# Block attention with VectorE transposes and a value product in strips of 32 rows

### What does this kernel compute?

```python
def _sparse_attention(x, src, dst, wq, bq, wk, bk, wv, bv, wo, bo):
    q = (x @ wq + bq).reshape(N, H, Dh) * Dh ** (-0.5)      # H = 4, Dh = 128
    k = (x @ wk + bk).reshape(N, H, Dh)
    v = (x @ wv + bv).reshape(N, H, Dh)
    scores = jnp.einsum('ehd,ehd->eh', q[src], k[dst])
    smax = jax.ops.segment_max(scores, src, num_segments=N)
    ex = jnp.exp(scores - smax[src])
    denom = jax.ops.segment_sum(ex, src, num_segments=N)
    attn = ex / denom[src]
    out = jax.ops.segment_sum(attn[:, :, None] * v[dst], src, num_segments=N)
    return out.reshape(N, D) @ wo + bo

for i in range(NUM_BLOCKS):
    y = _cond_layer_norm(x, cond, s1_w[i], s1_b[i], b1_w[i], b1_b[i])
    x = x + _sparse_attention(y, ...)
    y = _cond_layer_norm(x, cond, s2_w[i], s2_b[i], b2_w[i], b2_b[i])
    x = x + (relu(y @ m_w1[i] + m_b1[i]) @ m_w2[i] + m_b2[i])
```

### What does the change do?

All sixteen block heads get a new pipeline. The transposes leave TensorE: VectorE turns 32x32 blocks of each normalized tile in SBUF (`turn3`), into a buffer shared by two heads in alternating layouts. The division moves to ScalarE (`divide3`). The value product becomes ten chunks of 16 strip matmuls a head, four for each block of 32 value rows, each on its own 32 of the 128 rows and into its own PSUM bank; it runs one head late. Chunks are taken in pairs in the odd score steps of the second and third head, and singly in the fourth; the fourth head's own ten chunks follow by themselves. For this the values go through DRAM and are loaded back four times, once for each 32 rows. The masks are loaded tile by tile into three slots in every head. The projections of the next head are cut into pieces of one PSUM bank, one in each score step.

```diff
+            def scores(b, h, t):
+                n = b * HEADS + h
+                q, k = qk[n % 2][:, 0, :], qk[n % 2][:, 1, :]
...
+                pe.wait_ge(shifted, G3 + T * n + t)
+                for c0, w0 in COLS:
+                    mm = pe.matmul(psA[0:TP, c0:c0 + w0], q[:, TP * t:TP * (t + 1)], k[:, c0:c0 + w0], start=True, stop=True)
+                mm.then_inc(raw_ready, 1)
+
+            def chunk(n, c):
+
+                if c == 0:
+                    pe.wait_ge(turned, G3 + T * (n + 1))
+                    pe.wait_ge(acc_taken, A3 + 4 * n)
+                if c % 4 == 0:
+                    pe.wait_ge(values_in, 64 * (3 * n + c // 4 + 1))
+                p = turned_at(n)
+                for k in range(4):
+                    block = 4 * c + k
+                    rows = min(32, N - 32 * block)
+                    for a_ in range(4):
+                        w = STRIP[a_]
+                        mm = pe.matmul(strip_ps[a_][:, 0:T * w], values4[32 * a_:32 * a_ + rows, block, :],
+                                       p[32 * a_:32 * a_ + rows, :, c, 32 * k:32 * k + w], start=(block == 0), stop=(block == NK - 1))
+                mm.then_inc(chunk_used, 1)
...
                 for h in range(HEADS):
...
+                    n = b * HEADS + h
+                    for t in range(T):
+                        scores(b, h, t)
+                        if h == HEADS - 1 and t:
+                            chunk(n - 1, t - 1)
+                        elif h and t % 2:
+                            chunk(n - 1, t - 1)
+                            chunk(n - 1, t)
+                        piece(b, h, t)
+                last = b * HEADS + HEADS - 1
+                chunk(last - 1, T - 1)
+                pe.wait_ge(shifted, G3 + T * (last + 1))
+                condition_tile(2 * b + 1, 0)
+                for c in range(T):
+                    chunk(last, c)
```

VectorE, ScalarE and the DMA queue:

```diff
+            def shift3(i):
+                dve.wait_ge(raw_ready, G3 + i + 1)
+                dve.wait_ge(m_in[i % 3], mask_loaded(i))
+                if i >= 2:
+                    dve.wait_ge(turned, G3 + i - 1)
+                settle(dve)
+                dve.tensor_tensor_reduce(strip_p[i % 2][0:TP, 0:N], psA[0:TP, 0:N], mask_slot[i % 3][0:TP, :], -1.0, NO_ROW,
+                                         ALU.add, ALU.min, own(shift2, i)).then_inc(shifted, 1)
+
+            def recip3(i):
+                dve.wait_ge(exped, G3 + i + 1)
+                dve.reciprocal(own(inv2, i), own(den2, i)).then_inc(inv_step, 1)
+
+            def turn3(i):
+
+                n, t = divmod(i, T)
+                dve.wait_ge(prob_ready, P3 + i + 1)
+                at_least(dve, chunk_used, T * (n - 1) + t + 1 if n else 0)
+                dve.transpose(turned_at(n, t), strip_p[i % 2].rearrange("p (c x) -> p c x", x=128)).then_inc(turned, 1)
...
+                        i = T * n + t
+                        shift3(i)
+                        if t or h:
+                            turn3(i - 1)
+                        recip3(i)
+                        if t == 0 and h >= 2:
+                            take_strips(n - 2)
+                        what, c = piece_of(h, t)
+                        if what == "v":
+                            take_values(n, c)
+                        if what == "k":
+                            copy_k(n + 1, COLS[c][0], COLS[c][1], piece_ps[:, 0:COLS[c][1]], 1)
...
+            def exponent3(i):
+                p = strip_p[i % 2][0:TP, 0:N]
+                act.wait_ge(shifted, G3 + i + 1)
+                act.activation(p, p, ACT.Exp, bias=own(shift2, i), scale=-1.0, accum_out=own(den2, i)).then_inc(exped, 1)
+
+            def divide3(i):
+                p = strip_p[i % 2][0:TP, 0:N]
+                act.wait_ge(inv_step, I3 + i + 1)
+                act.activation(p, p, ACT.Copy, scale=own(inv2, i)).then_inc(prob_ready, 1)
...
+            def mask_load(i):
+                s = m_in[i % 3]
+                sp.wait_ge(s, mask_loaded(i - 3))
+                sp.dma_start(mask_slot[i % 3][0:112, :], mask_dram[i % T][0:112]).then_inc(s, 16)
+                sp.dma_start(mask_slot[i % 3][112:TP, :], mask_dram[i % T][112:TP]).then_inc(s, 16)
...
+            def values_load(n, p):
+                sp.wait_ge(value_out, 16 * (3 * n + p + 1))
...
+                for a_ in range(4):
+                    sp.dma_start(values4[32 * a_:32 * (a_ + 1), k0:k1, :],
+                                 value_dram[32 * k0:32 * k1, :].rearrange("(k p) d -> p k d", p=32)).then_inc(values_in, 16)
```

More of the change, by code:

```diff
@@ L48 @@
 R = 3
-PARTS = {3: (0, (0, 1, 2, 3)), 4: (0, (4, 5, 6)), 5: (0, (7, 8, 9)),
-         6: (1, (0, 1, 2, 3)), 7: (1, (4, 5, 6)), 8: (1, (7, 8, 9)), 9: (2, (0, 1, 2, 3))}
+NP = 1280
+NK = NP // 32
+STRIP = (32, 32, 32, TP - 96)
 VALUE_TILES = ((0, 1, 2, 3), (4, 5, 6, 7), (8, 9))
@@ L178, in program @@
         cond_h = OT[0:16, FC - 1, :]
+        turned_p = MP[:, 0:T * NP]
+        strip_p = [MP[:, T * NP + NP * i:T * NP + NP * (i + 1)] for i in range(2)]
+        qk = [QK, MP[:, 12 * NP:12 * NP + 2 * N].rearrange("p (a n) -> p a n", a=2)]
+        values4 = MP[:, 12 * NP + 2 * N:16 * NP + 2 * N].rearrange("p (k d) -> p k d", d=DH)
+        mask_slot = [OT[:, 2, :], OT[:, 3, :], MP[:, 16 * NP + 2 * N:16 * NP + 3 * N]]
         angle, turns = condT[:, :], VH[0:64, 0:N]
@@ L237, in program @@
         arow_in = [sem(f"arow_in{i}") for i in range(2)]
-        recip1, eye1, inv_ready, inv_taken, layer_w_in = (sem(n) for n in ("recip1", "eye1", "inv_ready", "inv_taken", "layer_w_in"))
+        eye1, inv_ready, inv_taken, layer_w_in = (sem(n) for n in ("eye1", "inv_ready", "inv_taken", "layer_w_in"))
         bias_in, bias_added, skip_ready, skip_added = (
@@ L254, in program @@
         var_ready, std_ready, rstd_ready, y_turned, y_placed = (sem(n) for n in ("var_ready", "std_ready", "rstd_ready", "y_turned", "y_placed"))
-        cond_w_in, bo_in, mb_in = sem("cond_w_in"), sem("bo_in"), sem("mb_in")
+        cond_w_in, bias3_in = sem("cond_w_in"), sem("bias3_in")
+        chunk_used, value_out, values_in, pads_cleared = (sem(n) for n in ("chunk_used", "value_out", "values_in", "pads_cleared"))
         x3_added, x_normed = sem("x3_added"), sem("x_normed")
@@ L324, in freed, with turned_at, piece_of, mask_loaded @@
             return max(j for j in range(per) if j % R == i) - per + 1
-        def group_of(t):
-            return next(k for k, (first, n) in enumerate(GROUPS) if first <= t < first + n)
+        def turned_at(n, t=None):
+            major, minor = (("c", "t"), ("t", "c"))[n % 2]
+            v = turned_p.rearrange(f"p ({major} {minor} x) -> p t c x", t=T, x=128)
+            return v if t is None else v[:, t]
+        def piece_of(h, t):
+            if t < 3:
+                return "v", t
+            if t < 9 and h + 1 < HEADS:
+                return "qk"[(t - 3) // 3], (t - 3) % 3
+            return None, 0
+        def mask_loaded(i):
+            return 64 + 32 * (i // 3 + 1)
         block = ctx.enter_context(nc.Block())
@@ L427, in attention_weights @@
                     sp.wait_ge(proj_ready, proj_at(b - 1, 1) + T)
+                    for i in range(3):
+                        mask_load(b * HEADS * T + i)
                 else:
@@ L468, in _, with value_store @@
             attention_weights(0)
+            def mask_load(i):
[3 more added lines that the diff above has]
+                sp.dma_start(mask_slot[i % 3][112:TP, :], mask_dram[i % T][112:TP]).then_inc(s, 16)
+            def value_store(n, p):
+                sp.wait_ge(v_done, 3 * n + p + 1)
+                if n:
+                    sp.wait_ge(values_in, 64 * (3 * n + p - 2))
+                tiles = VALUE_TILES[p]
+                rows = value_dram[128 * tiles[0]:128 * (tiles[-1] + 1), :]
+                sp.dma_start(rows.rearrange("(t p) d -> p t d", p=128), vh[:, tiles[0]:tiles[-1] + 1, :]).then_inc(value_out, 16)
+            def values_load(n, p):
+                sp.wait_ge(value_out, 16 * (3 * n + p + 1))
+                at_least(sp, values_in, 64 * (3 * n + p))
+                if n:
+                    sp.wait_ge(chunk_used, T * (n - 1) + (4, 8, T)[p])
+                k0, k1 = 4 * VALUE_TILES[p][0], 4 * (VALUE_TILES[p][-1] + 1)
+                for a_ in range(4):
+                    sp.dma_start(values4[32 * a_:32 * (a_ + 1), k0:k1, :],
+                                 value_dram[32 * k0:32 * k1, :].rearrange("(k p) d -> p k d", p=32)).then_inc(values_in, 16)
             for t in range(T):
@@ L474, in _ @@
                     sp.wait_ge(agg_ready, T)
-                    for j in range(T):
-                        m_rows(j, mask_dram, 64)
+                    for i in range(3):
+                        mask_load(i)
             sp.wait_ge(bias_added, T)
@@ L482, in _ @@
                     sp.wait_ge(v_done, b * 3 * HEADS)
-                sp.dma_start(bias3[0:TP, :], a["bo"][b].partition_broadcast(TP)).then_inc(bo_in, 16)
```

(173 more changed lines are left out.)

83 lines of the change are left out of this document (26 added, 57 removed).

### What did one profiled run look like?

The page is one execution under the profiler, slowest core; times in us unless marked ns, Lnnn a source line. Parts: engine busy times, 40 slices in busy tenths (PEclk is TensorE's granted clock), DMA queues, the critical chain, the costliest instruction groups (busy, mean ns, idle before and its releaser), DMA issues.

```text
span 3066.0 us, 34319 instructions
## 1 busy us (share of the span) xinstructions
PE 2856.8 (93%) x13533; PEld 1811.3 (59%) x13533; DVE 1539.9 (50%) x2874; ACT 1057.7 (34%) x1426; POOL 114.7 (4%) x96
## 2 busy tenths in 40 slices
PE   8989999988786799999999999999999999999999
PEld 5778444477665345666544666644666644666644
DVE  8773868468886354333434333444334444333354
ACT  2233544257776312323311333311333311333221
POOL 0000000010000001000001000011000010100010
PEclk9989999989998999999999999999999999999999
DMA  5244111010204003001000000001000101000101
GB/s 167 66 140 107 69 55 67 30 35 18 61 21 124 14 27 100 1 1 41 1 29 25 1 1 28 15 15 39 1 1 5 38 15 35 4 1 1 42 1 67
DMA packets 50063, 115.28 MB, mean 38 GB/s; under 512 B 18017, under 2 KB 18272, under 8 KB 47484
## 3 DMA queue, kind: packets, MB, share of 16 engines
q1 hardware_dynamic: 49097, 112.07, 12.0%
q10 hardware_dynamic: 816, 1.12, 0.1%
HBM read 89.22 MB, written 23.95 MB: 37 GB/s over the span
## 4 chain that ended last, share of the span: by engine, by line
PE 90%; DVE 5%; ACT 3%; issue 1%; DMA 0%; DVEq 0%; ACTq 0%
PE psA L1703 12%; PE psA L1657 8%; PE psC L1339 6%; PE psD L1339 6%; PE psC L1642 5%; PE psD L1642 5%; PE psB L1332 4%; PE psB L1478 3%; PE psB L1431 3%; PE psA L1431 3%; DVE PT L906 3%; PE psC L1729 3%; PE psA L1621 3%; PE psC L1750 2%; PE psD L1750 2%; PE psC L1431 2%
## 5 line engine op out<-in xcount | busy, mean ns | idle before, releaser
L1703 PE MATMUL psA<-QK 128*125 128x512 f32 (+1 forms) x960 | 369.5, 519 | 65.3 <-DVE cols L906 58.7
L906 DVE CUSTOM_DVE_ANT_0 PT<-psA,M 125x1250 f32<-125x1250 f32 x160 | 233.6, 1460 | 325.6 <-PE psA L1703 325.6
L587 ACT ACTIVATE PT<-psB 125x1250 f32<-125x1250 f32 x160 | 195.0, 1219 | 537.3 <-PE psB L1332 505.9
L1703 PEld LDWEIGHTS psA<-QK 128*125 128x125 f32 x960 | 172.7, 187 | 254.0 <-issue 163.6
L577 ACT ACTIVATE PT<-PT,cols 125x1250 f32<-125x1250 f32 x170 | 225.6, 1327 | 208.2 <-DVE cols L906 207.3
L1657 PE MATMUL psA<-XT,WS 128*128 128x512 f32 (+1 forms) x672 | 245.6, 521 | 7.2 <-DVE PT L1167 6.2
L1332 PE MATMUL psB<-ident_sb,PT 125*125 125x125 f32 x1700 | 216.2, 274 | 13.6 <-DVE PT L917 7.6
L1332 PEld LDWEIGHTS psB<-ident_sb,PT 125*125 125x125 f32 x1700 | 212.4, 190 | 20.2 <-issue 12.7
L1657 PEld LDWEIGHTS psA<-XT,WS 128*128 128x128 f32 x672 | 128.3, 192 | 123.5 <-issue 115.3
L1339 PE MATMUL psC<-PT,VH 125*128 125x375 f32 (+1 forms) x640 | 179.4, 426 | 0.0
L1339 PE MATMUL psD<-PT,VH 125*128 125x375 f32 (+1 forms) x640 | 179.2, 426 | 0.0
(11 more groups left out here) (293 smaller groups left out, 4379.1 us busy)
## 6 DMA issues: line engine op xcount, KB each, us to landing
PT<-in_spline_w SPq DMA_DIRECT2D x18, 1024.0 KB, 4.8
WS<-in_m_w SPq DMA_DIRECT2D x8, 1024.0 KB, 5.3
count_t_dram<-PT SPq DMA_DIRECT2D x10, 546.9 KB
count_dram<-PT SPq DMA_DIRECT2D x10, 546.9 KB
mask_dram<-M SPq DMA_DIRECT2D x10, 546.9 KB
M<-count_t_dram SPq DMA_DIRECT2D x10, 546.9 KB
M<-count_dram SPq DMA_DIRECT2D x10, 546.9 KB
M<-mask_dram SPq DMA_DIRECT2D x10, 546.9 KB
```

Source lines behind the costliest of these rows:

```text
L587: act.activation(pt[0:TP, k % 2, :, c:c + TP], blocks_B[0:TP, :, 0:TP], ACT.Copy).then_inc(placed, 1)
L906: dve.tensor_tensor_reduce(slot(i), source, M[0:TP, i % T, :], -1.0, NO_ROW, ALU.add, ALU.min, own(shift2, i)).then_inc(shifted, 1)
L1703: mm = pe.matmul(psA[0:TP, c0:c0 + w0], QK[:, 0, TP * t:TP * (t + 1)], QK[:, 1, c0:c0 + w0], start=True, stop=True)
```

### How fast was the old version?

| | |
|---|---|
| median of 3 runs | 3062.49 us (3062.42 to 3067.16) |
| the profiled execution | 3067.89 us, span 3066.0 us, mean granted clock 0.982 |
| TensorE matmul busy | 2856.8 us, 93% |
| TensorE weight loads busy (they overlap matmuls) | 1811.3 us, 59% |
| VectorE busy | 1539.9 us, 50% |
| ScalarE busy | 1057.7 us, 34% |
| DMA | 115.28 MB, mean 38 GB/s |
| chain that ended last | TensorE 90%, VectorE 5%, ScalarE 3%, issue 1% |

### What happened to the run time?

Run time went down by 5.6%.

The changed kernel takes 2893.2 us (median of 4 runs, 2889.26 to 2895.18), the kernel before, in the same rounds, 3064.8 us. The ratio is 0.9437, with a 95% interval of 0.9421 to 0.9454: 171.6 us less.

What follows compares the result with a forecast made beforehand. The prediction took TensorE to bound the block attention. From 3062 us it took 203 us for transposes and added 10 us of net costs, giving 2869, called 2865 us, with a range of 2805 to 2970.

Steps and rivals of the forecast that it cites:

- TensorE sets the time in the block attention: Block attention: TensorE is busy in 93% of the span, and waits in a score step are short, 0.65 us.
- The transposes were priced at 203 us: Sixteen heads: taking 1600 of 1700 transposes off TensorE saves 216.2 x 1600/1700 = 203 us.
- Four strip matmuls run side by side: Value product: four matmuls on 32 rows each run together, so the product keeps its price of 358.6 us.
- The costlier course: Value product: strips don't fully overlap, 0.127 us each, 5120 take 650 us, kernel about 3155 us; chance of slower 0.11.
- VectorE and ScalarE take the work without reaching TensorE's step: Heads: VectorE turns 32x32 blocks, ScalarE loses a 1.22 us copy but takes the division; neither should reach TensorE's step.
- Waits that go were set against new costs, and 10 us were charged on top: Block attention: vanishing waits cancel against switches, first head's short steps, last head's lone value product and loads; 10 us more charged.
- going from full matmuls to strips and back: Block attention: about twenty switches a block at an estimated 0.2 to 0.4 us each, 16 to 32 us in all.
- Loads of masks and values were expected to cost a few us in the last head: Last head: masks and four value copies, close to 10 MB a head, plus three weight loads cost a few us of waiting.

### Why the prediction held, and where its sum was off

The kernel was forecast at 2865 us (2805 to 2970) and took 2893.2 us, 171.6 us less than before. The direction and the mechanism were right. The main term was too large.

**TensorE sets the time in the block attention.** Right. With 1600 transposes that nothing reads put back on TensorE, the changed kernel took 3039.65 us, 146.4 us more. This is the main cause of the outcome: TensorE no longer turns the probabilities, and it was the engine that everything waited for. By the starts of its matmuls the transposes held it for 45.7 us of each block's 319.2 us of attention; the attention now takes 275.5 us, 43.7 us less.

**The transposes were priced at 203 us.** This is the term that was mis-sized. They were taken at their group's busy time, 216.2 us for 1700, or 0.127 us each. A tile's ten transposes last 1.25 us in the timeline, but where the next matmul waits for nothing it starts 1.09 us after the first of them: the end of one matmul lies over the start of the next. 28 of a block's 40 tiles were of that kind, and 12 stood ahead of a wait and had the full 1.25 us. That makes 183 us for the 160 tiles, 8 us of it in ends that nothing overlapped, so the term was 20 us too large, or 29 us by the 1.09 us alone. The forecast was 28 us too low. The rest is small: 4 us of rounding down in the forecast's own sum, 2 us by which the kernel before was slower in the rounds of the comparison, and stretches outside the attention that differ by some 4 us. By the same trace the net of waits and new costs, below, was 2 us smaller than charged.

**Four strip matmuls run side by side.** Right. The prediction took this from two 17-row matmuls that start 0.01 us apart. In the changed kernel four 32-row strips start within 0.02 us, and a round of four follows every 0.27 us. With two of the four left out nothing changed where the strips stand between full matmuls: a pair of chunks took 4.51 us either way. (The kernel as a whole took 2974.4 us then, with TensorE's clock at half where the strips stand alone; see below.) The costlier course, in which each strip matmul costs what a transpose costs, would have given about 3155 us. The Trainium skill, "TensorE: Matmul & The Clock Gate", section "Measured speedup vs the span model", lists 3.07x for four such row tiles of 512 columns. In a long stream of rounds this case does better: a full-height matmul of 512 columns takes 0.43 us here by its starts, so 320 columns of one take 0.27 us, and four strips of 320 take that same 0.27 us, 4x. The product as a whole did not keep its price: it takes 91.9 us a block where it took 84.9.

**VectorE and ScalarE take the work without reaching TensorE's step.** Right but for the ends. A VectorE transposition of a tile takes 1.51 us and is waited for by the value product only once a block, 6.7 us in all. The Trainium skill, "VectorE: DVE Perf Modes", section "The three transpose paths", says that VectorE turns only 32x32 blocks. The kernel lives with that by giving each 32-row strip its own matmul.

**Waits that go were set against new costs, and 10 us were charged on top.** The two sides nearly cancel. Between a block's first scores and its projection TensorE's waits fell from 16.7 to 6.4 us, and the new costs are 12.4 us: 7.0 for the strips, 4.3 for scores and pieces, and 1.0 for conditioning matmuls that moved in from behind. Over four blocks that is 41 us against 50, so 8 us more where 10 were charged. The prediction put going from full matmuls to strips and back at 0.2 to 0.4 us, twenty times a block. It is about 0.3: 0.21 us in the strips' own rows and 0.1 in the scores ahead of them, some 6 us a block. Another 1.7 of the strips' 7.0 us is the clock, which fell to 0.50 for 3.4 us in the fourth head's own product in three of the four blocks; this the prediction did not have.

**Loads of masks and values were expected to cost a few us in the last head.** Nearly nothing came of it. A late tile of the mask held TensorE up once, for 1.8 us, in the first block's last head. With the mask loads cut to a tenth of their width, all but three of each block's forty, the kernel took 2889.3 us, 3.9 us less and within the uncertainty. DMA traffic went from 115 to 262 MB at that price.

**Pairs of chunks.** The forecast counted twenty switches between full and strip matmuls and gave the pairing no term of its own. With the second and third head's chunks taken one in each step in place of two in every other step the kernel took 2893.39 us, the same; the trace has a head 0.9 us longer. The pairing is not what made the kernel faster.

### What carries over to other kernels?

Price work taken off a pipelined engine by the distance between starts in the timeline, not by its group's busy time, which here was a tenth too high (203 us against 183). Even that is not what the work costs once the order around it has changed: put back into the new kernel, as many transposes cost 146 us. A product whose operand is only available in 32-row blocks can be cut into four strips on different rows and banks. Here that cost 7 us a block on top of 85, and it freed TensorE of 46 us of transposes, as VectorE had room. Look at the stretches where the strips stand alone: there the clock fell, for 3.4 us with four strips and for the whole stretch with two.

### What did the runs show of the hardware that was not expected?

- With two of the four strips left out and nothing else between them, TensorE's granted clock was 0.50, the 1.2 GHz level, for 47.8 us in each block. It fell between 0.4 us ahead of the product's start and 1.0 us behind it, TensorE having waited for 1.63 us, and TensorE shows as busy all the time until the product's end. Ten chunks took 43.65 us in place of 24.52, and the kernel 2974.4 us in place of 2893.2 although it did less work. With four strips in the same place, behind a wait of 1.66 us, the clock came back to 1.00 after 3.4 us where it fell at all. Mixed with full matmuls inside the heads, two strips kept 1.00 too. The Trainium skill, "TensorE: Matmul & The Clock Gate", section "What's actually happening", puts the clock down to how busy TensorE has been. If that is read as the profile's busy time, a stretch without a gap should have got the high level back; here it did not, and what differed was the strips left out. Why they matter is not shown.
- With four strips the clock does not always fall there. In the first block it stayed at 1.00 behind the same wait of 1.66 us, and the ten chunks took 22.8 us; in the other three it was 0.50 for 3.4 us, and they took 24.5 us. With transposes ahead of the product it stayed at 1.00 in all four blocks, at 22.8 us, behind a wait of 1.58 us. So the wait alone does not decide it.
- The strips of a round are not tied to each other. The three of 320 columns start within 0.02 us and every 0.27 us. The fourth, of 290 columns, starts with them at first, but in the long product of the second block it comes 0.245 or 0.29 us after its last one and up to 0.13 us off the other three.
- Taking away 83 of 262 MB of DMA traffic moved the time by 3.9 us, within the uncertainty: at 127 to 190 GB/s in the slices of the heads, the engines hardly felt it.
